# Shorter lags between the stages of attention, its end written out by itself, and value matmuls over the non-zero columns

### What does this kernel compute?

```python
h = tok(x, W, b)                  # patches of 16 frames, stride 8: (64 clips, 46 patches, 128)
h = h + attn(layernorm(h))        # 8 heads of 16, softmax(q k^T / 4) v, then w_out and b_out
h = h + ffn(layernorm(h))
# ffn: 64 experts, hidden 256, each token takes its best 42
logits = x @ router_w + router_b
probs = softmax(logits)
top_w, top_idx = top_k(probs, 42)
comb = scatter(softmax(top_w), top_idx)
hid = gelu(einsum('td,edh->teh', x, w1) + b1)
out = einsum('ted,te->td', einsum('teh,ehd->ted', hid, w2) + b2, comb)
```

### What does the change do?

- The lags shrink: scores run in the turn of their quad's projection, transpose, mixing and output projection one turn behind it. The second norm of a group starts two turns earlier, and the transposes of gates run inside the turns for the first groups.
- What came in seven turns after the embedding is now one explicit list per engine. In it the norms of the last groups use further PSUM banks and buffers in `xn`, the last transposes of attention use banks 6 and 7.
- The matmuls of the values take only the 64 non-zero columns, and ScalarE copies them in two parts into a buffer whose other columns were set to zero once.
- At the start the identity is made first, only the rows of the frame buffer that no frame fills are zeroed (on VectorE), the first group's frames are issued on two queues, and the second group's frames ahead of the expert weights.

```diff
+        def norm_buffers(g):
+
+            at, of = (free_at, gflat) if g <= LAST_MIXED else (g % 2 * 3 * GN, xn)
+            return [of[:, at + k * GN:at + (k + 1) * GN] for k in range(3)]
...
+        LN_BANK, TOKEN_BANK, COMB_BANK = 4, 5, 2
+
+        def norm_bank(g):
+
+            return 5 if g in (GROUPS - 3, GROUPS - 1) else LN_BANK
+
+        def flip_bank(i, j):
+
+            return 6 + j if i >= EMBED_TURNS - 4 else j
+
...
-        EMBED_TURNS = 2 * GROUPS
-        TURNS = EMBED_TURNS + 7
+        COMBINED = {(0, 1): GROUPS - 2, (1, 1): GROUPS - 1}
...
-
-            late = {"centre": (18, 0), "square": (18, 1), "variance": (18, 2), "eps": (18, 2), "invert": (18, 2),
-                    "spread": (18, 4), "scaled": (18, 4), "x_hi": (18, 4), "x_lo": (18, 4), "logits": (19, 0),
-                    "q0": (19, 2), "exp": (19, 2), "q1": (19, 3), "q2": (19, 4), "gates": (19, 4), "q3": (20, 1), "cw": (20, 1)}
-            if g == GROUPS - 3:
...
-            at, pos = {"centre": (8, 4), "square": (9, 0), "variance": (9, 0), "eps": (9, 0), "invert": (9, 0),
-                       "spread": (9, 2), "scaled": (9, 2), "x_hi": (9, 3), "x_lo": (9, 4), "logits": (9, 3),
-                       "q0": (9, 3), "exp": (9, 4), "q1": (10, 0), "q2": (10, 2), "gates": (10, 3), "q3": (11, 1), "cw": (11, 4)}[what]
-            return 2 * g + at, pos
+            return t // 2 - 1 if t % 2 == 0 and t >= 2 else None
+
+        NORM_AT = {"centre": (6, 4), "square": (7, 0), "variance": (7, 0), "eps": (7, 0), "invert": (7, 0),
+                   "spread": (7, 2), "scaled": (7, 2), "x_hi": (7, 3), "x_lo": (7, 4), "logits": (7, 3),
+                   "q0": (7, 3), "exp": (7, 4), "q1": (8, 0), "q2": (8, 1), "gates": (8, 2), "q3": (9, 0), "cw": (9, 3),
+                   "combine": (11, 3)}
 
...
+            at, where = NORM_AT[what]
+            g = (t - at) // 2
+            return [g] if (t - at) % 2 == 0 and pos == where and 0 <= g < GROUPS else []
...
-            for p in range(GP):
-                frames(0, p)
+            for p in range(0, GP, 2):
+                frames(sp, 0, p)
...
                              w2[bass.ds(e, 1), :, :].rearrange("a (j p) d -> p (a j) d", j=2)).then_inc(w_loaded[slot], 16)
 
+            for p in range(GP):
+                sp.wait_ge(s_xt, 2 * p + 2)
+                frames(sp, 1, p)
             for e in range(2):
                 weights(e, e)
-            with sp.Fori(1, GROUPS) as g:
+            with sp.Fori(2, GROUPS) as g:
                 for p in range(GP):
                     sp.wait_ge(s_xt, (g - 1) * XT_STEPS + 2 * p + 2)
...
         def _(pool):
-            pool.memset(gflat[:, 0:GP * STRIDE * D], 0.0).then_inc(s_xzero, 1)
+            pool.memset(ident[:, :], 0.0).then_inc(s_ident, 1)
+            pool.wait_ge(s_ident, 1)
+            pool.affine_select(out=ident[:, :], in_=ident[:, :], compare_op=ALU.not_equal, fill=1.0, base=0,
+                               pattern=[[-1, P]], channel_multiplier=1).then_inc(s_ident, 1)
             pool.memset(pool_tick[:, :], 0.0).then_inc(s_tick, 1)
-            pool.memset(ident[:, :], 0.0).then_inc(s_const, 1)
...
                 if i:
                     pe.wait_ge(at_s["q"], i)
-                if i >= 3:
-                    pe.wait_ge(at_s["res"], i - 2)
+                if i >= 2:
+                    pe.wait_ge(at_s["res"], min(i - 1, QUADS - 3))
+                if i >= 9:
+                    pe.wait_ge(r_s["ct"], min((i - 7) // 2, LAST_MIXED - 1))
                 tok = xn[:, i * QN:(i + 1) * QN]
...
                     for u in range(2):
-                        mm = pe.matmul(V_PS[64 * u:64 * u + keys, a * D:(a + 1) * D], xn[:, at_col:at_col + keys],
-                                       wv_half[:, u, :], start=True, stop=True)
+                        half = wqkv_sb[:, 2 * D:3 * D].rearrange("p (c v d) -> p c v d", v=2, d=HD)[:, :, u, :]
+                        mm = pe.matmul(V_PS[64 * u:64 * u + keys, a * D // 2:(a + 1) * D // 2].rearrange("p (c d) -> p c d", d=HD),
+                                       xn[:, at_col:at_col + keys], half, start=True, stop=True)
                 mm.then_inc(at_s["qk"], 1)
...
                 if i:
                     pe.wait_ge(at_s["sub"], i)
-                if i >= 2:
-                    pe.wait_ge(at_s["pt"], i - 1)
+                if 1 <= i <= QUADS - 4:
+                    pe.wait_ge(at_s["pt"], i)
...
 
                 pe.wait_ge(at_s["p"], i + 1)
-                pe.wait_ge(at_s["sub"], min(i + 2, QUADS))
+                if i > QUADS - 4:
+                    pe.wait_ge(at_s["pt"], i)
...
 
                 pe.wait_ge(at_s["pt"], i + 1)
-                pe.wait_ge(at_s["q"], min(i + 3, QUADS))
+                pe.wait_ge(at_s["q"], min(i + 2 + (i == QUADS - 3), QUADS))
...
-            def combine(g, bank):
+            def combine(g, projected=QUADS):
 
                 pe.wait_ge(r_s["cw"], g + 1)
-                if g >= 2:
-                    pe.wait_ge(r_s["ct"], g - 1)
+                pe.wait_ge(at_s["q"], projected)
+                if g:
+                    pe.wait_ge(r_s["ct"], g)
                 for k, at_col in enumerate(rt_cols):
-                    mm = pe.transpose(ps[0:E, bank, at_col:at_col + P], comb[:, (g * RT + k) * E:(g * RT + k + 1) * E],
+                    mm = pe.transpose(ps[0:E, COMB_BANK, at_col:at_col + P], comb[:, (g * RT + k) * E:(g * RT + k + 1) * E],
...
                 mm.then_inc(r_s["t"], 1)
 
-            for t in range(TURNS):
+            for t in range(EMBED_TURNS):
+                if t == 1:
+                    pe.wait_ge(s_small, 16 * 8)
+                    pe.transpose(ps[:, LN_BANK, 0:P], b1_raw[:, :], ident[:, :]).then_inc(s_b1t, 1)
                 for pos in range(5):
-                    if pos == 0:
-                        if t == EMBED_TURNS:
-                            pe.wait_ge(s_tok_out, GROUPS)
-                            pe.transpose(ps[:, TOKEN_BANK, 0:P], b1_raw[:, :], ident[:, :]).then_inc(s_b1t, 1)
-                        if quad(t, 4) is not None:
-                            scores(t - 4)
-                        if quad(t, 3) is not None:
-                            project_in(t - 3)
-                        if first_norm(t) is not None:
-                            first_centre(first_norm(t))
+                    if pos == 0 and quad(t, 3) is not None:
+                        project_in(t - 3)
+                    if pos == 0 and first_norm(t) is not None:
+                        first_centre(first_norm(t))
+                    for g in due(t, pos, "variance"):
+                        second_variance(g)
+                    if pos == 1 and quad(t, 4) is not None:
+                        flip(t - 4)
                     if pos == 1 and first_norm(t) is not None:
-                        variance(first_norm(t), ln)
+                        variance(first_norm(t), ln, LN_BANK, sq)
+                    for g in due(t, pos, "spread"):
+                        second_spread(g)
+                    if pos == 2 and quad(t, 4) is not None:
+                        weigh(t - 4)
+                    if pos == 2 and quad(t, 3) is not None:
+                        scores(t - 3)
                     if pos == 3 and first_norm(t) is not None:
-                        spread(first_norm(t), ln)
-                    for g in due(t, pos, "variance"):
-                        variance(g, l2)
-                    for g in due(t, pos, "spread"):
-                        spread(g, l2)
...
+                        spread(first_norm(t), ln, LN_BANK, diag)
+                    if pos == 3 and quad(t, 4) is not None:
+                        project_out(t - 4)
                     for g in due(t, pos, "logits"):
                         logits(g)
+                    for g in due(t, pos, "combine"):
+                        combine(g, t - 2)
                     for g in due(t, pos, "centre"):
                         second_centre(g)
-                    if pos == 2 and quad(t, 5) is not None:
-                        flip(t - 5)
-                    if pos == 3 and quad(t, 5) is not None:
-                        weigh(t - 5)
-                    if pos == 4 and quad(t, 5) is not None:
-                        project_out(t - 5)
                     if pos < 4:
                         unit(t, pos)
-                for g in COMBINED.get(t, ()):
-                    if t == EMBED_TURNS + 1:
-                        pe.wait_ge(s_b1, 1)
-                    combine(g, COMB_BANK[g])
+
+            Z = GROUPS - 1
+            project_in(QUADS - 3)
+            first_centre(Z)
+            second_centre(Z - 2)
+            variance(Z, ln, LN_BANK, sq)
+            flip(QUADS - 4)
+            second_variance(Z - 2)
+            scores(QUADS - 3)
+            weigh(QUADS - 4)
+            spread(Z, ln, LN_BANK, diag)
+            project_out(QUADS - 4)
+            second_spread(Z - 2)
```

(242 more changed lines are left out.)

189 lines of the change are left out of this document (75 added, 114 removed).

### What did one profiled run look like?

One profiled execution on the slowest core, in us unless ns is written; L12 is line 12 of the kernel. 1 busy time (PEld: TensorE's weight loads), 2 busy tenths in 40 slices (PEclk: granted clock), 3 DMA queues, 4 the chain that ended last, 5 costly groups with the idle time before them and its releaser, 6 DMA issues.

```text
span 1329.1 us, 21737 instructions
## 1 busy us (share of the span) xinstructions
PE 1272.7 (96%) x6828; PEld 1050.7 (79%) x6828; DVE 1108.8 (83%) x1349; ACT 949.9 (71%) x1437; POOL 331.4 (25%) x296
## 2 busy tenths in 40 slices
PE   5999998669999999999999999999999999999998
PEld 4888875447888888888888888888888888888886
DVE  3456765548999999999999999999999999999997
ACT  2455543347878888787878887878788887888786
POOL 3234433311222222222222222222222222222220
PEclk8999997659999999999999999999999999999999
DMA  5322100043333333333333333333233333333321
GB/s 171 98 71 66 29 1 1 1 122 104 111 107 107 107 107 107 107 107 111 118 116 123 116 107 107 107 107 107 107 107 107 112 121 117 122 114 107 107 99 46
DMA packets 44850, 129.69 MB, mean 98 GB/s; under 512 B 4818, under 2 KB 32786, under 8 KB 36754
## 3 DMA queue, kind: packets, MB, share of 16 engines
q1 hardware_dynamic: 44818, 129.26, 29.7%
HBM read 126.98 MB, written 2.26 MB: 97 GB/s over the span
## 4 chain that ended last, share of the span: by engine, by line
PE 92%; DVE 3%; ACT 2%; SPq 1%; issue 1%; POOL 1%; DMA 0%; DVEq 0%; ACTq 0%; POOLq 0%
PE ps L689 13%; PE ps L679 13%; PE ps L678 13%; PE ps L680 13%; PE ps L691 13%; PE ps L690 13%; PE ps L488 2%; PE ps L472 1%; PE ps L489 1%; PE ps L490 1%; PE ps L544 1%; PE ps L561 1%; PE ps L496 1%; PE ps L572 1%; PE ps L510 1%
## 5 line engine op out<-in xcount | busy, mean ns | idle before, releaser
L869 ACT ACTIVATE gbuf<-ps,b_col 128x512 f32<-128x512 f32 (+1 forms) x768 | 511.8, 666 | 200.6 <-PE ps L680 200.3
L1066 DVE TENSOR_TENSOR gbuf<-gbuf,cbuf 128x1024 f32<-128x1024 f32 (+1 forms) x384 | 511.5, 1332 | 73.2 <-ACT gbuf L869 62.6
L1073 DVE TENSOR_TENSOR parts_lo<-gbuf,parts_hi 128x1024 fp32r<-128x1024 f32 (+1 forms) x384 | 475.1, 1237 | 6.1 <-ACT parts_hi L878 6.1
L878 ACT ACTIVATE parts_hi<-gbuf 128x1024 fp32r<-128x1024 f32 (+1 forms) x384 | 390.3, 1017 | 4.0 <-DVE gbuf L1066 4.0
L689 PE MATMUL ps<-parts_lo,w_hi 128*128 128x512 f32 (+1 forms) x768 | 299.6, 390 | 0.7 <-DVE parts_lo L1073 0.7
L679 PE MATMUL ps<-x_hi,w_lo 128*128 128x512 f32 (+1 forms) x768 | 295.0, 384 | 0.0
L680 PE MATMUL ps<-x_hi,w_hi 128*128 128x512 f32 (+1 forms) x768 | 294.5, 383 | 0.0
L678 PE MATMUL ps<-x_lo,w_hi 128*128 128x512 f32 (+1 forms) x768 | 294.0, 383 | 0.1
L691 PE MATMUL ps<-parts_hi,w_hi 128*128 128x512 f32 (+1 forms) x768 | 293.5, 382 | 0.0
L690 PE MATMUL ps<-parts_hi,w_lo 128*128 128x512 f32 (+1 forms) x768 | 293.0, 382 | 0.0
L379 POOL TENSOR_TENSOR pool_tick<-eps_cols 128x1 f32<-128x1 f32 x62 | 12.0, 193 | 768.1 <-PE ps L691 768.1
(11 more groups left out here) (125 smaller groups left out, 885.6 us busy)
## 6 DMA issues: line engine op xcount, KB each, us to landing
cbuf<-comb_scratch SPq DMA_DIRECT2D x62, 1472.0 KB, 6.4
w_raw<-in_L_ffn_w SPq DMA_DIRECT2D x128, 128.0 KB, 5.9
gbuf<-in_x SPq DMA_DIRECT2D x32, 256.0 KB
gbuf<-in_x SPq DMA_DIRECT2D x32, 112.0 KB
cbuf<-comb_scratch SPq DMA_DIRECT2D x4, 512.0 KB, 4.7
out_y<-cbuf SPq DMA_DIRECT2D x5, 256.0 KB, 2.8
W_raw<-in_L_tok_W SPq DMA_DIRECT2D x1, 1024.0 KB, 4.9
cbuf<-comb_scratch SPq DMA_DIRECT2D x2, 448.0 KB, 4.5
```

The costliest lines, as they stand in the source:

```text
L869: act.activation(gbuf[:, gs, s:s + m], ps[:, 6 + t % 2, 0:m], ACT.Gelu, bias=b1_col[:, b, :]).then_inc(gelu_done, 1)
L878: act.activation(g_hi[:, gs, s:s + n], gbuf[:, gs, s:s + n], ACT.Copy).then_inc(hi_done, 1)
L1066: dve.tensor_tensor(gbuf[:, gs, s:s + n], gbuf[:, gs, s:s + n], cbuf[:, cs, s:s + n], ALU.mult).then_inc(mul_done, 1)
L1073: dve.tensor_tensor(g_lo[:, gs, s:s + n], gbuf[:, gs, s:s + n], g_hi[:, gs, s:s + n].bitcast(F32), ALU.subtract).then_inc(lo_done, 1)
```

### How fast was the old version?

| | us |
|---|---|
| median of 3 runs (1330.38 to 1333.28) | 1331.72 |
| the profiled execution's own time | 1330.83 |
| its span in the trace | 1329.1 |
| TensorE (PE) busy | 1272.7 (96%) |
| VectorE (DVE) busy | 1108.8 (83%) |
| ScalarE (ACT) busy | 949.9 (71%) |
| GpSimd (POOL) busy | 331.4 (25%) |

### Did it help?

Run time went down by 2.2%.

| | us |
|---|---|
| before, median (1330.38 to 1333.28) | 1331.36 |
| after, median of 4 runs (1302.30 to 1303.13) | 1302.63 |
| ratio | 0.9783, interval 0.9766 to 0.9800 |

The change makes the kernel 28.7 us faster. The profiled execution of after has a span of 1300.6 us, against 1329.1.

The account below looks back on a forecast made before the run. The prediction took a chain over start, turns (TensorE's work) and tail as the bound, with the experts untouched: 1331.7 - 8 + 6 - 31 + 2 = about 1300 us, between 1287 and 1313.

Parts of the forecast that it names:

- start -8: Before the first embedding matmul: small memset, identity first, two queues and group 1 ahead of weights take 8 of 16.2 us off.
- turns with embedding +6: In the 176.1 us of turns: values save 5 us, moved work adds about 9 and new stalls some 2, +6 us.
- tail -31: In the 84.4 us tail: moved work, cheaper values and interleaving leave about 53 us, 31 less.
- first expert blocks +2: In the 15.6 us first expert blocks: still waiting for the last group's gates, with more routing left over, +2 us.
- The values' term: In the turns: half the columns save an estimated 0.4 us per quad, 5 us over 13 quads.
- The other side: In the turns: norm, scores, mixing and gate transposes moved from the tail add about 9 us, new stalls some 2.
- hide nothing there now: In the turns: TensorE is busy 171.5 of 176.1 us, so the lags hide nothing and work counts.
- interleaving three quads and three norms: In the tail: with separate PSUM banks and buffers for the norms, it should close most of TensorE's 26.8 us idle.
- the 10.6 assumed: In the tail: moved work and cheaper values leave about 47 us of TensorE's 57.6 us busy time.
- VectorE would stay beneath it: In the tail: VectorE's remaining routing and softmax, some 31 us, stays beneath the forecast tail of about 53 us.
- The way to the other side: In the turns: serial softmax, GpSimd and transposes stall TensorE about 4 us in 13 turns, 1350 us; slower given 0.04.

### Why was the prediction right, and where it missed?

The forecast was 1300 us (1287 to 1313), faster with a chance of 0.94; 1302.6 us was measured. The total is right, but it is a sum of four terms (start -8, turns with embedding +6, tail -31, first expert blocks +2) of which three missed by 3.6 to 11 us, and these misses cancel.

**The main cause of the gain** is the schedule: with only the lags, the written-out end and the norms' further banks and buffers, and the start and the value matmuls as before, the kernel took 1310.9 us against 1331.2, 20.3 of the 28.7 us, and its tail (from the last tokens to the first expert block) 61.9 us against 84.4. Undoing the value matmuls costs 4.8 us and undoing the start 2.9; the three together give 28.0. Inside the schedule it is the lags that bring most of it; the order written out by hand for the end brings nothing over the plain tables. When the lists at the end were replaced by further turns of the same tables, the kernel took 1297.4 us, 5.2 us less, with a tail of 58.7 us. When then the second norm, the routing and the gates' transposes were put two turns later, as before, it took 1308.9 us, with a tail of 70.1 us and turns 3.0 us shorter. So 11.4 of the 25.7 us between a tail of 84.4 and one of 58.7 belong to the earlier norm and routing.

The 14.3 us that are left, between 84.4 and 70.1, were not taken apart by a run, but the traces show most of them as work that is gone. This tail and that of before hold the same norms (ten centring matmuls each), but in this one the scores are 48 matmuls instead of 64 and the mixing 128 instead of 160, one quad less, which the shorter lags of attention put into the turns; TensorE is busy 46.4 us instead of 57.6. About 1 us of that is the cheaper values. TensorE's idle time is only 3.1 us less (26.8 to 23.7). The banks and buffers of the last norms and the old tables of the last groups are in these 14.3 us as well. A sign that the banks count is the longest wait in the tail of before, where a norm's centring stood until VectorE had read the previous group's logits out of the one PSUM bank that they shared:

```profile
PE ps L496 <- DVE rflat L1009: 6.0, 1, 6.0
```

What the banks are worth was not measured.

**Why it pays** to move work ahead: in the turns TensorE nearly always has embedding to do, so another engine's answer is there when its turn comes, and the clock stays up. In the tail the pieces wait for each other and for the most part run at the lower clock. In the chain of waits of after, a norm's centring, two matmuls, took half as long where the clock was up (start, us, what):

```profile
191.52 0.83 PE ps L508 x2
241.63 1.61 PE ps L508 x2
```

The windows around the two, with the clock as the third number from the end, and one between them:

```profile
190.18:200.00 9.82, 8.36 (x102) 5.72 (x102) 7.03 (x33) 6.32 (x17) 7.28 (x7) 1.00 0.01 2
230.00:240.00 10.00, 6.61 (x50) 4.50 (x50) 2.41 (x9) 1.72 (x4) 2.31 (x4) 0.50 0.00 1
240.00:252.27 12.27, 8.48 (x25) 4.89 (x26) 5.53 (x41) 3.64 (x10) 3.01 (x4) 0.50 0.41 130
```

The clock granted over the whole tail was 0.67 of full, against 0.99 in the turns. The Trainium skill (TensorE: Matmul & The Clock Gate, What's actually happening) states that TensorE runs at 2.4 GHz when busy and at 1.2 GHz when it was idle. The trace agrees on the two levels, 1.00 from 190 to 200 us and 0.50 from 230 to 252 us; TensorE was busy 8.4 of 9.8 us in the first of these stretches and 15.1 of 22.3 in the second, so less, but far from idle, and 5.5 of the 10 us before the second.

**The start, 8 us off in the forecast, 4.4 in the trace and 2.9 by the times.** The term was mis-sized. Of the 16.2 us of waits for constants and frames, 10.6 stayed: with the identity made first, the transposes waited 6.9 us for their weights by DMA, which took the constants' place; the frames of group 0 then cost 0.9 us more of waiting and those of group 1 still 2.8 us. Which of the memset, the two queues and the place of the expert weights brings the gain was not told apart.

**The turns, +6 us in the forecast, -4.9 measured.** This is the step that failed. The values' term held (5 us forecast; with 128 columns again the turns grew by 4.6). The other side did not: the moved work was priced at 9 us and 2 us of new stalls were added. With the schedule alone, the turns took 176.4 us against 176.1. By their own durations the groups of matmuls that moved in add up to 7.7 us there, near the 9, but TensorE's busy time rose by 3.9 us only (171.5 to 175.4): matmuls overlap, and durations of some 260 us in all fill 171.5 us of busy time in the turns of before. TensorE's idle time fell by 3.6 us (4.6 to 1.0), as the waits that the old order had at the logits of the second norm went away, instead of new stalls coming:

```profile
PE ps L616 <- DVE gbuf L942: 3.6, 3, 1.4
```

The old turns also had two stretches at a lower clock, 0.85 from 163 to 173 us and 0.81 from 193 to 200 us; the new ones, which end at 190.2 us, show 1.00 from 163 to 173 us and from 183 to 190 us.

```profile
163.00:173.00 10.00, 8.89 (x82) 7.80 (x81) 6.70 (x22) 3.88 (x10) 4.63 (x5) 0.85 0.01 2
193.00:200.00 7.00, 5.64 (x56) 4.61 (x54) 3.06 (x6) 2.88 (x7) 2.51 (x3) 0.81 0.01 2
```

TensorE was busy 8.9 of 10 and 5.6 of 7 us in them. That the lags "hide nothing there now" was read from a busy share of 171.5 in 176.1 us; it left out the waits in the other 4.6 us and the clock around some of them. How the smaller rise divides between overlap and clock was not measured.

**The tail, -31 us in the forecast, -22.3 measured.** The direction and most of the size were right; the step that missed is that interleaving three quads and three norms would close most of the idle time. TensorE's busy time fell by 15.4 us (57.6 to 42.2), more than the 10.6 assumed, but its idle time only by 6.9 (26.8 to 19.9), not by some 20. The tail stays a chain across all engines, at 0.67 of the full clock. That VectorE would stay beneath it was right: it was busy 29.8 of 62.1 us, and with the search for the gates to drop left out for the last three groups, it had 4.8 us less to do there and the tail was 0.4 us shorter.

**The first expert blocks, +2 us in the forecast.** They took 0.6 us more, and the experts behind them 2.5, for which the forecast had nothing. With that search left out the blocks took 15.0 us against 16.2, so routing that is left over does delay them. The 2.5 us lie mostly in the experts' first 41.5 us, in which TensorE got through 169 instructions instead of 177; why was not traced. In the other kernels with the new schedule the experts took 1030.4 to 1032.3 us, 0.8 to 2.7 us over before.

**The way to the other side** was that the shorter lags would put softmax, GpSimd's multiplications and the transposes in series and stall TensorE about 4 us in each of 13 turns. It did not come: TensorE waited 1.0 us in all the turns of after. Mask, softmax and transposes, now within a turn or two, still had the embedding's matmuls to hide behind.

**What was luck**: the total came within 3 us of 1300 because the turns, forecast 10.9 us too high, made up for the start and the tail, forecast 3.6 and 8.7 us too low.

### What carries over to other kernels?

Before a pipeline's end is ordered by hand, shorten the lags, so that less is left for the end: putting the norms and their routing two turns later took 3 us off the turns with embedding and laid 11 us on the tail behind them. Then run the plain tables to the end and time that first; here it beat the written-out order by 5.2 us. A stretch that reads 97% busy can still give up a few waits, and take in work for less than its own durations: matmuls of 7.7 us raised the busy time by 3.9 us and the stretch by 0.3.

### What did the runs show of the hardware?

The value matmuls' mean duration fell from 279 to 228 ns in the turns when the right-hand side went from 128 to 64 columns, and sixteen of them from 1.02 to 0.61 us in the chain. The time did not halve, but nearly all that these matmuls lost in their own durations (5.3 us) came out of the stretch (4.6 us).

Moving frames to a second queue cost ScalarE 4.7 us of issuing (1.5 to 6.2 us) and put off its table load to 6.3 us from 0.8. It delayed nothing, as the transposes ahead of ScalarE's first copy waited for their DMA until 6.9 us.
